# Normalising, epsilon, maxima splitting and weight masking placed on ScalarE and GpSimd in place of VectorE

**Profiler page.** How to read it: one execution, slowest core, us unless ns; L and a number is a source line. 1 busy time by engine, 2 the same in 40 slices (tenths; PEclk the granted TensorE clock), 3 DMA queues, 4 the chain that set the end, 5 groups by cost and what they waited for, 6 DMA issues and landing times. The chain is left out here.

```text
span 945.6 us, 16322 instructions
## 1 busy us (share of the span) xinstructions
PE 744.3 (79%) x4590; PEld 512.2 (54%) x4590; DVE 690.6 (73%) x3925; ACT 471.5 (50%) x922; POOL 312.7 (33%) x302
## 2 busy tenths in 40 slices
PE   3469723688898885988899686988898788779797
PEld 1024312434666364755666364755666366568685
DVE  4458199589967997689957978589957995995300
ACT  3035712247345853467346653467345745645542
POOL 6000224012423364231423254241422244433353
PEclk9569956569989999989899989989889999979998
DMA  6920104300010026000010117000010001000000
GB/s 177 312 82 2 41 23 126 80 2 7 1 34 2 8 89 140 2 14 1 1 34 1 32 39 168 1 13 2 1 34 1 8 1 35 1 7 1 6 1 6
DMA packets 23736, 36.36 MB, mean 38 GB/s; under 512 B 2399, under 2 KB 21779, under 8 KB 22035
## 3 DMA queue, kind: packets, MB, share of 16 engines
q1 hardware_dynamic: 22923, 28.98, 12.2%
q10 hardware_dynamic: 720, 6.30, 1.8%
HBM read 25.45 MB, written 9.62 MB: 37 GB/s over the span
## 5 line engine op out<-in xcount | busy, mean ns | idle before, releaser
L1051 POOL TENSOR_TENSOR hh<-xe_mem 128x512 f32<-128x512 f32 x128 | 163.7, 1280 | 310.0 <-ACT xe_mem L818 304.5
L1119 DVE TENSOR_REDUCE nmax<-bank 128x1 f32<-128x512 f32 x256 | 166.3, 685 | 94.3 <-PE bank L673 93.6
L1174 DVE MATCH_REPLACE8 Sc<-top_next,Sc 128x77 f32<-128x77 f32 x768 | 161.5, 229 | 0.0
L818 ACT ACTIVATE xe_mem<-bank 128x512 f32<-128x512 f32 x128 | 76.3, 596 | 154.1 <-PE bank L797 153.9
L797 PE MATMUL bank<-x2T,w_sb 128*128 128x256 f32 x512 | 145.3, 410 | 4.6 <-issue 3.2
L803 PE MATMUL bank<-hh,w_sb 128*128 128x256 f32 x512 | 138.8, 395 | 10.5 <-POOL hh L1051 10.5
L797 PE MATMUL bank<-xeT,w_sb 128*128 128x256 f32 x512 | 138.0, 393 | 0.0
L673 PE MATMUL bank<-KS,QS 96*128 96x512 bf16 x256 | 110.0, 456 | 27.8 <-DMA QS<-parts_q 25.5
L871 ACT ACTIVATE pool_mem<-bank 128x512 f32<-128x512 f32 x192 | 106.9, 639 | 36.7 <-PE bank L689 33.2
L803 PEld LDWEIGHTS bank<-hh,w_sb 128*128 128x128 f32 x512 | 99.2, 199 | 34.9 <-POOL hh L1051 16.6
L797 PEld LDWEIGHTS bank<-x2T,w_sb 128*128 128x128 f32 x512 | 102.7, 205 | 28.4 <-issue 8.2
(11 more groups left out here) (135 smaller groups left out, 938.3 us busy)
## 6 DMA issues: line engine op xcount, KB each, us to landing
w_sb<-in_w ACTq DMA_DIRECT2D x3, 2048.0 KB, 24.1
parts_k<-kq_p SPq DMA_DIRECT2D x12, 384.0 KB, 2.9
KS<-parts_k SPq DMA_DIRECT2D x12, 384.0 KB
QS<-parts_q SPq DMA_DIRECT2D x12, 384.0 KB
pool_mem<-parts_qc SPq DMA_DIRECT2D x21, 192.0 KB
parts_q<-kq_p SPq DMA_DIRECT2D x12, 128.0 KB, 1.8
parts_qc<-qc_p SPq DMA_DIRECT2D x24, 64.0 KB, 1.6
pool_mem<-in_x SPq DMA_DIRECT2D x4, 256.0 KB, 3.0
```

What stands on the lines that cost most here:

```text
L818: return nc.scalar.activation(out, in_, ACT.Identity, **more)
L1051: tt(hh[:, i % 2, :], sg[:, i % 2, :], h3s[:, i % 2, :], ALU.mult).then_inc(s["hidden_done"], 1)
L1119: v.tensor_reduce(nmax[:, g, j, t:t + 1], ring[place % RING][:, :], AX.X, ALU.max, negate=True).then_inc(s["maxed"], 1)
L1174: v.match_replace(tile, top, tile, TAKEN).then_inc(s["select_step"], 1)
```

**Old kernel.**

| | before |
|---|---|
| median of 3 runs | 940.39 us |
| the profiled execution's own time, and its span | 947.46 us, 945.6 us |
| TensorE (PE) matmuls busy | 744.3 us, 79% |
| VectorE (DVE) busy | 690.6 us, 73% |
| ScalarE (ACT) busy | 471.5 us, 50% |
| GpSimd (POOL) busy | 312.7 us, 33% |
| VectorE: epsilon, 32 of 128x2 (L1085) | 7.4 us |
| VectorE: scaling of the inner norm into hn, 16 of 128x128 (L1090) | 7.1 us |
| VectorE: splitting of maxima, 64 of 128x16 (L1129 to L1132) | 14.4 us |
| GpSimd: inverse root by power, 32 of 128x2 (L976) | 22.3 us |

**Reference program.**

```python
# self-attention
scores = einsum('bhqd,bhkd->bhqk', q, k) / sqrt(8)
out = softmax(scores) @ v                      # then wo, bo, residual
h = out @ wo + bo + x
h = (h - mean(h)) * rsqrt(var(h) + 1e-5) * gamma + beta
x = layernorm(x + h)
# cross-attention, N = 77
scores = einsum('bhsd,bhnd->bhsn', Q, K) / sqrt(8)
topk_scores, topk_indices = top_k(scores, 32)
context = softmax(topk_scores) @ V[topk_indices]
x = layernorm(x + context @ Wo.T + bo)
# experts
comb = the two largest of softmax(x @ wg), renormalised, zero elsewhere
for e in range(8):
    out += comb[:, e] * ((silu(x @ w1[e]) * (x @ w3[e])) @ w2[e])
x = layernorm(x + out)
```

**Change tried.** Four pieces of VectorE work go elsewhere. The masking multiply is made of two instructions: ScalarE turns each group of selected scores in place into 1 where the marker stands and 0 elsewhere (Relu of score divided by the marker, which is now -2^125), and GpSimd multiplies the exponentials with it. The mask is a step of its own, one place behind the fourth round; only the very last group of the last unit is masked on VectorE as before. Scaling becomes two ScalarE activations with a scale and a bias per partition. The epsilon, and the bias -mean * rstd, become small GpSimd operations beside the power. The splitting of the negated row maxima into three bfloat16 parts goes to GpSimd. Some places of the tables move by one.

```diff
-TAKEN = -3.0e38
+TAKEN = -2.0 ** 125
-VALUE_FRONT = ((7, 15), (2,))
-JOIN = (..., (16, 19, 20, 21, 25, 29, 30, 33, 39))
+VALUE_FRONT = ((7, 16), (2,))
+JOIN = (..., (17, 19, 20, 21, 25, 29, 30, 33, 39))
-VALUE_MIDDLE = ((3, 7), (3, 11, 20))
+VALUE_MIDDLE = ((3, 8), (3, 11, 20))
+MASK_LAG = 1
+def selections(x, first, last, places):
+    picks = numbered(x, "select", first, last)
+    rows = [(("mask", x, i // 4), place + MASK_LAG) for (_, _, i), place in zip(picks, places) if i % 4 == 3]
+    return merge(spread(picks, places), spread([step for step, _ in rows], [place for _, place in rows]))
+def masks_here(x, g):
+    return x.is_unit(NU - 1) and g == G - 1
 # TensorE
-                        te.wait_ge(s["masked"], x.nth(i, G))
+                        if masks_here(x, i):
+                            te.wait_ge(s["masked_last"], 1)
+                        else:
+                            te.wait_ge(s["masked"], x.nth(i, G))
 # ScalarE
+            def normalise(dst, ready, finished, x):
+                act.wait_ge(s[ready], x.nth())
+                for t in range(T):
+                    last = copy(dst[:, t, :], hres[:, t, :], scale=rstd[:, t:t + 1], bias=shift[:, t:t + 1])
+                last.then_inc(s[finished], 1)
+                    elif name == "mask" and not masks_here(x, i):
+                        act.wait_ge(s["picked"], x.nth(i, G))
+                        part = Sc[:, x.par, 8 * i:8 * i + 8, :]
+                        nc.scalar.activation(part, part, ACT.Relu, scale=1.0 / TAKEN).then_inc(s["marked"], 1)
 # GpSimd
             def inverse_root(ready, result, x):
                 pool.wait_ge(s[ready], x.nth())
-                tt(rstd[:, :], veps[:, :], neg_half[:, :], ALU.pow).then_inc(s[result], 1)
+                link(tt(veps[:, :], mv[:, :, 1], epsilon, ALU.add))
+                link(tt(rstd[:, :], veps[:, :], neg_half, ALU.pow))
+                link(tt(shift, shift, rstd[:, :], ALU.mult))
+                tt(shift, zero, shift, ALU.subtract).then_inc(s[result], 1)
+                    elif name == "split_max":
+                        pool.wait_ge(s["maxed"], x.nth(HT * i + HT - 1, MT))
...
+                        link(tt(part[:, :, 0], whole, none, ALU.subtract))
+                        link(tt(rest, whole, part[:, :, 0], ALU.subtract))
+                        link(tt(part[:, :, 1], rest, none, ALU.subtract))
+                        tt(part[:, :, 2], rest, part[:, :, 1], ALU.subtract).then_inc(s["max_split"], 1)
+                    elif name == "mask" and not masks_here(x, i):
+                        rows = slice(8 * i, 8 * i + 8)
+                        pool.wait_ge(s["exp_first"], x.nth(i, G))
+                        pool.wait_ge(s["marked"], x.nth(i, G))
+                        tt(Ec[:, rows, :], Ec[:, rows, :], Sc[:, x.par, rows, :], ALU.mult).then_inc(s["masked"], 1)
 # VectorE
-                v.tensor_scalar(veps[:, :], mv[:, :, 1], EPS, None, ALU.add).then_inc(s[ready], 1)
-            def normalise(dst, ready, finished, x):
-                dve.wait_ge(s[ready], x.nth())
-                for t in range(T):
-                    last = v.tensor_scalar(dst[:, t, :], hres[:, t, :], mv[:, t, 0:1], rstd[:, t:t + 1], ALU.subtract, ALU.mult)
-                last.then_inc(s[finished], 1)
+                last.then_inc(s[ready], 1)
+                    if name in ("tail_project", "join_project", "ffn_out") and normed:
+                        dve.wait_ge(s[normed[0]], normed[1].nth())
-                    elif name == "split_max":
...
-                            passed = chosen = chosen + 56
-                            dve.wait_ge(s["select_step"], chosen)
-                            dve.wait_ge(s["exp_first"], x.nth(g, G))
-                            rows = slice(8 * g, 8 * g + 8)
-                            v.scalar_tensor_tensor(Ec[:, rows, :].rearrange("p a b -> p (a b)"),
-                                                   Sc[:, x.par, rows, :].rearrange("p a b -> p (a b)"), TAKEN,
-                                                   Ec[:, rows, :].rearrange("p a b -> p (a b)"), ALU.is_equal,
-                                                   ALU.mult).then_inc(s["masked"], 1)
+                            passed = chosen = chosen + 48
+                            last.then_inc(s["picked"], 1)
```

More of the change, by code:

```diff
@@ L149 @@
 SELECT_FRONT = ((0, 3, 6, 13), ())
-VALUE_FRONT = ((7, 15), (2,))
-JOIN = ((6, 8, 10, 12, 15, 21, 27, 32, 39), (16, 19, 20, 21, 25, 29, 30, 33, 39))
+VALUE_FRONT = ((7, 16), (2,))
+JOIN = ((6, 8, 10, 12, 15, 21, 27, 32, 39), (17, 19, 20, 21, 25, 29, 30, 33, 39))
 FIRST = ((28, 41, 44, 50, 55), (26, 38, 43, 48, 53))
@@ L180, in schedule_self @@
         spread(named(tail, *TAIL[len(TAIL_MIDDLE[before]):]), TAIL_FRONT[before]),
-        spread(numbered(select, "select", 4 * G - len(SELECT_FRONT[before]), 4 * G), SELECT_FRONT[before]),
+        selections(select, 4 * G - len(SELECT_FRONT[before]), 4 * G, SELECT_FRONT[before]),
         spread(numbered(select, "select_turn", G - len(VALUE_FRONT[before]), G), VALUE_FRONT[before]),
@@ L185, in schedule_self @@
         spread(named(first, "first_value") + numbered(first, "first_max", 0, G), FIRST[par]),
-        spread(numbered(first, "select", 0, len(SELECT_LATE[par])), SELECT_LATE[par]))
+        selections(first, 0, len(SELECT_LATE[par]), SELECT_LATE[par]))
     steps = []
-    for pos in range(MT + lag + VALUE_LAG + 1):
+    for pos in range(max(MT + lag + VALUE_LAG, *beside) + 1):
         if x is not None:
@@ L211, in schedule_rest @@
         spread(named(prep, "prep_turn", "prep_project"), PREP),
-        spread(numbered(select, "select", len(SELECT_LATE[par]), 4 * G - len(SELECT_FRONT[par])), SELECT_MIDDLE[par]),
+        selections(select, len(SELECT_LATE[par]), 4 * G - len(SELECT_FRONT[par]), SELECT_MIDDLE[par]),
         spread(numbered(select, "select_turn", 0, G - len(VALUE_FRONT[par])), VALUE_MIDDLE[par]),
@@ L243, in ramp @@
                    spread(named(first, "first_value") + numbered(first, "first_max", 0, G), RAMP_FIRST),
-                   spread(numbered(first, "select", 0, len(SELECT_LATE[1])), RAMP_SELECT))
+                   selections(first, 0, len(SELECT_LATE[1]), RAMP_SELECT))
     return [step for place in sorted(beside) for step in beside[place]]
@@ L274 @@
 )
-END_VALUE = ((2, 7, 16, 25), (46, 58, 70, 80))
+END_VALUE = ((2, 7, 16, 25), (46, 58, 70, 81))
 END_FIRST = (29, 31, 31, 31, 31)
@@ L279 @@
     (29, 32, 35, 38, 41, 44, 44, 49, 51),
-    (82, 85, 88, 91, 94, 97, 100, 100, 101),
+    (83, 85, 88, 91, 94, 97, 100, 100, 101),
 )
@@ L290, in epilogue @@
         spread(named(last, *TAIL), END_TAIL),
-        spread(numbered(left, "select", start, 4 * G), END_SELECT[0]),
+        selections(left, start, 4 * G, END_SELECT[0]),
         spread(numbered(left, "select_turn", 0, G), END_VALUE[0]),
@@ L295, in epilogue @@
         spread(named(last, "first_value") + numbered(last, "first_max", 0, G), END_FIRST),
-        spread(numbered(last, "select", 0, 4 * G), END_SELECT[1]),
+        selections(last, 0, 4 * G, END_SELECT[1]),
         spread(numbered(last, "select_turn", 0, G), END_VALUE[1]),
@@ L315 @@
 }
+NORMED = {"tail_norm": "norm1_done", "tail_norm2": "x1_done", "join_norm": "x2_done", "ffn_norm": "out_done"}
 RING_READ = {
@@ L359, in decoder_program @@
         iota = sb("iota", [P, E])
-        neg_half = sb("neg_half", [P, T])
+        constants = sb("constants", [P, 3, T])
+        neg_half, epsilon, zero = (constants[:, n, :] for n in range(3))
         pause = sb("pause", [P, 1])
@@ L405, in decoder_program @@
         rstd = sb("rstd", [P, T])
+        shift = mv[:, :, 0]
         x1 = sb("x1", [P, 2, T, P])
@@ L460, in decoder_program @@
             tail_turned x1T_done qc_proj qc_full qc_hi qc_rest qc_mid qc_low qc_saved qc_moved sc_ready sc_done
-            first_done less_max exp_first vcu_done masked weights_turned weights_done cvalue_done
+            first_done less_max exp_first vcu_done picked marked masked masked_last weights_turned weights_done cvalue_done
             oct_copied join_flipped jon_done join_backed jont_done join_projected jresid_done
@@ L883, in walk @@
                         copy(OnT[:, 1, :], misc[:, 0:U]).then_inc(s["jont_done"], 1)
+                    elif name == "tail_norm":
+                        normalise(hn, "rstd1_done", "norm1_done", x)
+                    elif name == "tail_norm2":
+                        ge(act, "jresid_done", x.unit(1, -1))
+                        normalise(x1[:, x.par], "rstd2_done", "x1_done", x)
+                    elif name == "join_norm":
+                        ge(act, "yresid_done", x.unit(1, -1))
+                        normalise(x2[:, x.par], "rstd3_done", "x2_done", x)
+                    elif name == "ffn_norm":
+                        normalise(yo, "rstd4_done", "out_done", x)
                     elif name == "tail_turn":
@@ L955, in _ @@
             pool.wait_ge(s["queries_clear"], 1)
```

(60 more changed lines are left out.)

**Outcome.** The kernel now needs 2.8% more time.

The changed kernel takes 967.55 us (median of 4 runs, 965.82 to 968.76) beside 940.04 us before (median of 4 as well, with one run more than at first): ratio 1.0282, 95% interval 1.0258 to 1.0305. It is 27.5 us slower; the prediction was 923 us with 904 to 941 us as its range. The profiled execution took 965.82 us, its span is 963.8 us.

What follows compares the result with a forecast made beforehand. VectorE and TensorE were taken to limit in turns; 2.5 us gained in each of six middle units (15 us) plus 2 us at the ends made 17 us, giving 923 us, range 904 to 941 us.

Steps and rivals of the forecast that it cites:

- the gain: Whole kernel: 15 us from the six middle units and 2 us from the ends, 17 us faster in all.
- 2.5 us for each of the six units in the middle: Middle units: perhaps half of some 11 us freed falls where VectorE limits, TensorE gaining 2.5 us a unit, 15 us together.
- 2 us at the ends: Ends of the kernel, where TensorE bounds the last experts: 2 us gained.
- The Relu was put at 0.78 us: Mask's Relu on ScalarE: near 0.78 us each, taken from the exponential of the same shape.
- the sums, 520 us for ScalarE and 390 us for GpSimd: Busy times after the change: ScalarE about 520 us, GpSimd about 390 us, both below the limit.
- the product, was put at 1.23 us: Mask's product on GpSimd: near 1.23 us each, taken from the subtraction of the same shape.
- the 87.7 us: VectorE work taken away (mask, scaling, inner norm, epsilon, splitting): 87.7 us, some 11 us a unit.
- the sum: Whole kernel: 15 us for six middle units plus 2 us for the ends, 17 us gained, giving 923 us.
- strongest way to slower: At the masks: in-order ScalarE and GpSimd stop for VectorE's round, queueing work and TensorE behind; 956 us; slower overall 0.11.
- price of 0.5 us at each of 32 masks: At each of 32 masks: 0.5 us lost beyond what is gained, giving 956 us.
- the second norm one to two microseconds earlier a unit: TensorE's 24.8 us wait for VectorE's second norm: ScalarE should give it one to two microseconds earlier a unit.

**Why the prediction was wrong.**

**The main cause.** The mask and the norms each make the kernel slower, and the splitting alone is a small gain. Moved one at a time into the kernel before, the mask gives a ratio of 1.0188, the norms 1.0138, the splitting 0.9959; all three give 1.0282. The mask and the norms free VectorE, but they put results that TensorE needs behind two more engines that work in order, and work that TensorE needs behind waits for VectorE and GpSimd. What VectorE saved, 81.8 us of busy time, does not come back as TensorE time: TensorE idles 221.9 us in the profile after, 201.3 us before.

**The step that failed** was the gain: "2.5 us for each of the six units in the middle" plus 2 us at the ends. The busy times were right in the main. The Relu was put at 0.78 us and took 0.751; the sums, 520 us for ScalarE and 390 us for GpSimd, came out at 513.9 and 387.2 us, GpSimd's in part by luck, since its largest new term, the product, was put at 1.23 us and took 1.49. VectorE did shed 81.8 of the 87.7 us. But TensorE's idle time grew by 20.6 us, where the sum had it shrink by 17. By the residuals behind the experts, the way from the first unit to the sixth became 7.7 us longer, where the sum had each middle unit 2.5 us shorter, and what lies behind it became 8.8 us longer, where the sum had the ends 2 us shorter. The sum treated a freed VectorE as time for TensorE, and priced the moved work by busy time against an average load; it put what the later results and the queues behind them cost at nothing.

**Late weights at the end.** The last units' selection stands beside experts in which the chain that ended last runs through TensorE. One VectorE instruction behind the fourth round (799 ns at least, 1015 ns in the mean) became a Relu of 751 ns behind ScalarE's queue and a product of 1490 ns behind GpSimd's. TensorE waits 10.5 us for the weights in the whole run, where it had waited 0.5 us, and the stretch between the last two joins went from 66.0 to 72.4 us. With the mask moved alone that stretch is 72.4 us too; with the last unit then masked on VectorE it is 68.2 us, and the time fell from 958.9 to 953.4 us. The late weights are shown by the trace; that they cost these 5 us is likely, since the intervals of the two times overlap and the two profiled spans do not differ. The product's price of 1.23 us had been taken from a subtraction with one broadcast input; the product has two full ones. The Trainium skill, "GPSIMD Engine Reference", section "Elementwise — side-by-side cycle accounting", has VectorE about twice as fast as GpSimd on an elementwise pair of inputs; the 1490 ns of the product beside the 799 ns of VectorE's masking of the same shape are in line with that.

**Standing.** The prediction's "strongest way to slower", two in-order engines that stop at the mask until VectorE has finished, with a time of 956 us, was the right direction, and its price of 0.5 us at each of 32 masks is what the mask moved alone lost (16.3 us). But it was too narrow as a mechanism, and that the price fits is luck. The same waits put into the kernel before, with VectorE still masking and no work moved, cost only 0.36%, although TensorE's waits for the turned weights' copies and for the next batch's addition grew nearly as in the changed kernel, by 10.3 and 9.9 us. In that profile they are made up for elsewhere: the wait for the second norm fell by 10.6 us, and TensorE idles 202.6 us in all, 1.3 us more than before. The scaling has the same fault, and the prediction did not see it: ScalarE stands 49.7 us (21.1, 23.9 and 4.7) for GpSimd's root and bias, at once behind the moments, with exponentials queued behind it. With the norms moved alone TensorE's waits for such exponentials rose from 9.3 to 20.2 us. ScalarE's waiting alone, with VectorE still scaling, costs 0.65%, about half of the 1.38% that the norms moved alone cost.

**What was right but worth little.** The prediction had ScalarE give TensorE the second norm one to two microseconds earlier a unit. TensorE's wait for it did fall, from 24.8 to 8.0 us, and with the norms alone moved the way from the residual's start to the copy of the transposed norm went from 18.9 to 19.7 us down to 16.8 to 17.7 us from the third unit to the seventh. But the wait fell nearly as far, to 10.3 us, with the mask alone moved and VectorE still scaling, so its fall says little of the scaling. In the first unit, where VectorE is not full (the digit of its slice from 94.6 us on is 1), the way grew, from 8.4 to 10.9 us: four linked GpSimd operations and two activations are longer than what they replace.

**What stays open.** Of the mask's 1.88%, its waits (0.36%), the moved places (0.44%) and the last unit (0.54%) were tried one by one; the remaining half per cent, probably late weights of the earlier units and the added work, was not separated, and it is no larger than the interval of the mask's own ratio (1.38 to 2.38%). The other half of the norms' cost was not separated either. The splitting is worth 0.41% alone, but about 1.2% beside the moved mask and 0.8% beside the moved norms; why was not tried. A change of ScalarE's function tables is no part of the cost: ScalarE loads one 18 times in both kernels. The profiled execution of before was 7 us above its median, so differences between single traces say less than the timed ratios.

**What to carry to other kernels.**

Price a move by when its result reaches the next engine, and by what else stands in the new engine's queue, not by busy time: two cheap instructions on two idle engines can cost more than one on the full one. A step that waits should stand on an in-order engine only as far down its list as its input is surely there; here the splitting, whose result is wanted six places later, gained 0.4%, while the mask, wanted two places later in the last unit, and the scaling lost 1.9 and 1.4%. That the distance decides is argued: no run moved the mask further down the lists. Move the parts of such a change one at a time, since a gain and two losses look like one result.

**What the runs showed of the hardware.**

Two of VectorE's instructions stretch while GpSimd works. In the kernel before, the 50 scalings of 128x128 with no GpSimd instruction beside them took 330 to 352 ns, and the 14 others 375 to 1906 ns; of the masks 18 stood alone and took 799 to 802 ns, and the 14 others took 801 to 1816 ns. One such place, from the timeline of the kernel before:

```profile
829.63 1.89 POOL L1043 TENSOR_TENSOR xe_mem<-x,comb 128x1024 f32<-128x1024 f32 x1
...
829.70 1.90 DVE L1090 TENSOR_SCALAR yT<-hres,mv,rstd 128x128 f32<-128x128 f32 x1 [0.80 <-POOL rstd L976]
```

VectorE's 342 ns instruction (its median) ends within 0.1 us of GpSimd's. It goes the other way too: of GpSimd's 128 products of the experts (hh, 128x512), three took 1693 to 1824 ns and the others at most 1310 ns, and each of the three began while a mask on VectorE ran. One of them:

```profile
354.12 1.36 DVE L1186 SCALAR_TENSOR_TENSOR Ec<-Sc,Ec 128x616 f32<-128x616 f32 x1
...
354.79 1.82 POOL L1051 TENSOR_TENSOR hh<-xe_mem 128x512 f32<-128x512 f32 x1
```

With the mask and the scaling off VectorE, the 128 products hh took 1260 to 1282 ns. The Trainium skill, "SBUF — State Buffer", section "Who interferes with whom", has a port pair that VectorE and GpSimd share and that the one that issues first holds for a whole instruction; these rows agree with that, but no run here took the ports apart from the rest.
